# Moving weight preparation: expert weight groups two steps later in the first attention, q/k/v splits in three tile steps of the first expert stage

## The chip, the cores and the metric

The kernel runs on one core of a Trainium2 chip. The metric is the device time of one launch in microseconds (us); several runs are taken and their median is compared. Engines: PE (TensorE, matmuls and transposes), DVE (VectorE), ACT (ScalarE), POOL (GpSimd), SP (SyncE, which here issues DMAs). They run side by side and wait for each other on semaphores; each works through its own instructions in the order in which the program gives them.

## The reference

Eight sequences of 512 tokens with 128 features pass through two layers. Each layer is an attention and a mixture of eight experts, of which two serve each token, with a layer norm ahead of each and a residual sum behind:

```
x = x + attn_a(layernorm(x))      # one head, causal, q and k of width 64
x = x + experts(layernorm(x))
x = x + attn_b(layernorm(x))      # 16 heads, causal, weights Q, K, V, W
x = x + experts(layernorm(x))
experts: score = x @ Wg.T; for the two best experts e of a token:
         y += score_e * (silu(x @ W1_e.T) * (x @ W2_e.T)) @ W3_e.T
```

All of it is float32. The kernel multiplies in a faster mode (fp32r) in three passes over a high and a low part of each operand. So every weight must be **split** once: ACT copies it into a rounded `hi`, DVE subtracts to get `lo`. The expert weights W1, W2, W3 and the W of the second attention must also be transposed by PE on the way.

## The kernel before, in words

There are four stages, one after the other: `attention_a`, `experts` ("f1"), `attention_b`, `experts` ("f2"). Each has its own program block for each engine, and a block's engines start when those of the block before have ended.

**The first attention** is a loop over steps s = -1 to 10 in which each engine's `body(s)` works on several sequences: scores of sequence s, products of s-1, the sum into the tokens of s-2, and the routing of s-3. Routing means: ACT normalises the tokens (`route_apply`, into `a_r_rows`), PE turns them and scores the experts, DVE ranks the scores (`route_rank`), PE counts, and DVE works out a row for each token in a table sorted by expert (`route_place`, whose last result is `a_r_slot`). GpSimd then writes the normalised rows there with eight indirect DMAs for each sequence (`route_scatter`, L669). `route_apply` of sequence b reuses a buffer, so it waits until the scatters of b-2 have landed. Steps 0 to 7 hold attention work; 8 to 10 are the tail, in which only routing is left for the last sequences, with GpSimd's scatters.

In between, the steps prepare weights. 18 **groups** `("w", i)` of up to four 128x128 tiles cover W1 (0 to 5), W2 (6 to 11) and W3 (12 to 17); groups 5 and 11 have two tiles. `group(s, j)` gives each step three of them, one in its middle (j = 0) and two towards its end (j = 1, 2). For each, PE transposes the tiles into one of three PSUM banks of a ring (L891), ACT writes `w_hi` (L329), DVE `w_lo` (L335). The ring's banks are used in the order of the list `order`, together with the other work; a bank comes free when its last reader has read it. W3 is loaded over the raw W1, so SP waits until group 5 has been transposed (L830), and SP's loads of Q, K, V and W (L833 to L836) stand behind that in its queue. Behind DVE's group 5 a memset clears the padding for W3 (L1069).

W is permuted by DVE (L1132), turned by PE in two groups `("wb", i)` (L898) and split, ahead of everything else in step 10. Q, K and V need no turn: `direct_hi` (L982, ACT) and `direct_lo` (L1074, DVE) split each in one instruction of 1024 columns. ACT has q and k at the end of step 9 and v at the end of step 10; DVE has q at the end of step 9, k behind the shift of step 10, and v ahead of `route_place` in step 10.

**An expert stage** is a loop over tile steps s, with 71 tiles of 128 routed rows. In step s, PE turns tile s (L1216), does gate and up of tile s-1 (L81 to L83), down of s-4 (L1250, L1252) and turns the hidden rows of s-2 (L1238). PE's `turn(s)` waits for `f_xs_lo` of tile s-1, since there is one turn bank. ACT does `f_xs_hi` of s, silu of s-1, `f_hid_hi` of s-2. DVE does `f_dest` and `f_xs_lo` of s, `f_hidden` of s-1, the sum `f_y_sb` of s-4 and `f_hid_lo` of s-2. GpSimd scatters the results.

Of the kernel before, what the change touches and what calls it, by code (L numbers as in the profile page):

```python
# [12 lines left out]
NB, T, D = 8, 512, 128  # L13
# [715 lines left out]
def attention_a(nc, g, pl, ins):  # L729


    Q, K, V, W, W3 = ins[5], ins[6], ins[7], ins[8], ins[12]
    NG, PER = 18, 3

    turns = lambda b: [("turn", b, k) for k in range(len(PT_BANKS))]

    def group(s, j):

        return PER * (s - 3) + j if s >= 3 and 0 <= PER * (s - 3) + j < NG else None

    order = [("wg", 0)]
    for s in range(-1, NB + 3):
# [11 lines left out]
    with ExitStack() as ctx:  # L754
# [32 lines left out]
        n_veps_done = sem("n_veps_done")  # L787
        n_rstd_done = sem("n_rstd_done")
        n_xn_done = sem("n_xn_done")
        b_in = [sem(f"b_in{i}") for i in range(4)]  # L790
        b_hi_done = sem("b_hi_done")
        b_lo_done = sem("b_lo_done")
        perm_done = sem("perm_done")
        padded = sem("padded")
        qkv_raw = [raw[:] for raw in g.qkv_raw]
# [15 lines left out]
            return ([w_perm[:, (4 * i + k) * P:(4 * i + k + 1) * P] for k in range(4)],  # L811
                    [by_tile(part[:, i * 4 * P:(i + 1) * 4 * P]) for part in g.b_w])

        def direct(i):

            hi, lo = (part[:].rearrange("p (h q) -> p h q", h=NH) for part in (g.b_q, g.b_k, g.b_v)[i])
            return qkv_raw[i].rearrange("p q h -> p h q"), (1.0 / 128, 1.0, 1.0)[i], hi, lo

        in_tiles = lambda count: lambda bank: bank[:, 0:count * P].rearrange("p (k w) -> p k w", w=P)
        block = ctx.enter_context(nc.Block())  # L820

        @block.sync
        def _(sp):
            sp.wait_ge(blank_set, 1)
            for c in range(NB):
                wait(sp, blanked[c % 2], c // 2 * NE * 16)
                for e in range(NE):
                    sp.dma_start(g.x_sorted[e * CAP + c * T:e * CAP + c * T + T, :].rearrange("(p r) c -> p (r c)", p=P),
                                 blank[:]).then_inc(blanked[c % 2], 16)
            ring_filled(sp, rg, ("w", 5))  # L830
            sp.dma_start(w3_raw.rearrange("p (e h) -> p e h", e=NE)[:, :, 0:EH],
                         W3.rearrange("e d h -> d e h")).then_inc(g.f_in[3], 16)
            ring_filled(sp, rg, ("v", 3))  # L833
            for i, w in enumerate((Q, K, V)):
                sp.dma_start(qkv_raw[i], w.rearrange("q d h -> d q h")).then_inc(b_in[i], 16)
            sp.dma_start(qkv_raw[3], W).then_inc(b_in[3], 16)  # L836
            for i in range(2):
                sp.wait_ge(blanked[i], NB // 2 * NE * 16)

# [134 lines left out]
        def _(act):  # L974
# [1 line left out]
                tiles, parts = weight_group(i)  # L976
                split_hi(nc, act, rg, ("w", i), parts[0], in_tiles(len(tiles)))

            def direct_hi(i):
                raw, scale, hi, lo = direct(i)  # L980
                act.wait_ge(b_in[i], 16)
                nc.scalar.activation(hi, raw, ACT.Copy, scale=scale).then_inc(b_hi_done, 1)  # L982

            def body(s):
                if s == NB + 2:
                    for i in range(2):
# [34 lines left out]
                        weights_hi(group(s, j))  # L1021
                if live(s):
                    head_transposed_hi(nc, act, rg, turns(s), pt, 0)
                if s == NB + 1:
                    direct_hi(0)
                    direct_hi(1)
                if s == NB + 2:
                    direct_hi(2)

            split_hi(nc, act, rg, ("wg", 0), g.wg[:], lambda bank: bank[:, 0:NE])  # L1030
            for s in range(-1, NB + 3):
# [3 lines left out]
        def _(dve):  # L1035
# [32 lines left out]
                if i == 5:  # L1068
                    nc.vector.memset(w3_raw.rearrange("p (e h) -> p e h", e=NE)[:, :, EH:HW], 0.0).then_inc(padded, 1)  # L1069

            def direct_lo(i):
                raw, scale, hi, lo = direct(i)
                dve.wait_ge(b_hi_done, i + 1)
                nc.vector.scalar_tensor_tensor(lo, raw, scale, hi.bitcast(F32), ALU.mult,  # L1074
                                               ALU.subtract).then_inc(b_lo_done, 1)

            def body(s):
                if s == NB + 2:
                    for i in range(2):
# [5 lines left out]
                    head_transposed_lo(nc, dve, rg, turns(s - 1), pt, 1)  # L1085
                if live(s - 3):
                    shift(nc, dve, g, rt.m, s - 3)
                if s == NB + 2:
                    direct_lo(1)
                if live(s - 1):  # L1090
                    head_transposed_lo(nc, dve, rg, turns(s - 1), pt, 2)
                if live(s):
# [27 lines left out]
                    nc.vector.tensor_tensor(y_lo[:], pv_bank[:], y_hi[:].bitcast(F32), ALU.subtract).then_inc(y_lo_done, 1)  # L1120
                if live(s):
                    split_lo(nc, dve, rg, ("v", s), v_parts[1], v_parts[0], v_bank)
                if s == NB + 2:
                    direct_lo(2)
                if live(s - 3):
                    route_place(nc, dve, g, rt, rg, s - 3)
                for j in (1, 2):
                    if group(s, j) is not None:
                        weights_lo(group(s, j))
                if s == NB + 1:  # L1130
                    dve.wait_ge(b_in[3], 16)
                    nc.vector.tensor_scalar(w_perm.rearrange("p (h v) -> p h v", h=NH),  # L1132
                                            qkv_raw[3].rearrange("p v h -> p h v"), 1.0 / NH, None,
                                            ALU.mult).then_inc(perm_done, 1)
                    direct_lo(0)

            for s in range(-1, NB + 3):
                body(s)
# [4 lines left out]
def experts(nc, g, name, pl, out=None):  # L1143


    NX, NY = 8, 4
    with ExitStack() as ctx:
        sb = lambda n, s, d: ctx.enter_context(nc.sbuf_tensor(f"{name}_{n}", s, d))
        pb = lambda n: ctx.enter_context(nc.psum_tensor(f"{name}_{n}", [P, 512], F32))
# [31 lines left out]
        if out is not None:  # L1181
            yc_in = [sem(f"yc_in{b}") for b in range(NB)]
            yc_summed = sem("yc_summed")
            summing = sem("summing")
            added = sem("added")
            stored = sem("stored")
        block = ctx.enter_context(nc.Block())

        @block.sync
# [79 lines left out]
        @block.scalar  # L1269
        def _(act):  # L1270
            for s in range(NT + 2):
                if s < NT:
                    act.wait_ge(xs_turned, s + 1)
                    wait(act, up_full, s - 2)
                    nc.scalar.activation(xs_parts[s % 3][0][:], turn_bank[:, 0:P], ACT.Copy).then_inc(xs_hi_done, 1)
                i = s - 1
                if 0 <= i < NT:
                    act.wait_ge(gate_full, i + 1)
                    wait(act, hidden_done, i - 1)
                    nc.scalar.activation(act_gate[i % 2][:], gate_bank[i % 2][:, 0:EH], ACT.Silu).then_inc(silu_done, 1)  # L1280
                i = s - 2
                if 0 <= i < NT:
                    act.wait_ge(hid_turned, i + 1)
                    wait(act, y_full, i - 2)
                    nc.scalar.activation(hid_parts[i % 3][0][:], hid_bank[i % 2][:, 0:HW], ACT.Copy).then_inc(hid_hi_done, 1)  # L1285
            if out is not None:
                for b in range(NB):
                    act.wait_ge(added, b + 1)
                    act.dma_start(out[b * T:b * T + T, :].rearrange("(t p) d -> p t d", p=P),
                                  g.x_tok[:, b * QT:b * QT + QT, :]).then_inc(stored, 16)  # L1290

        @block.vector
        def _(dve):
            dve.wait_ge(pl.table_done, 2)
            dve.wait_ge(cleared, 4)
            for s in range(NT + 4):
# [21 lines left out]
                if 0 <= i < NT:  # L1318
                    dve.wait_ge(hid_hi_done, i + 1)
                    hi, lo = hid_parts[i % 3]  # L1320
                    nc.vector.tensor_tensor(lo[:], hid_bank[i % 2][:, 0:HW], hi[:].bitcast(F32),  # L1321
                                            ALU.subtract).then_inc(hid_lo_done, 1)
            if out is not None:
                for b in range(NB):
                    rows = g.x_tok[:, b * QT:b * QT + QT, :]
# [425 lines left out]
def build(nc, ins, out):  # L1751
    g = Shared()
    g.spent = []
    with ExitStack() as ctx:
# [29 lines left out]
        with ExitStack() as half:  # L1784
            pl = Plan(nc, half, "f1_p")
            with ExitStack() as first:
# [11 lines left out]
                loaded = lambda n: g.spent.append(first.enter_context(nc.semaphore(n))) or g.spent[-1]  # L1798
                g.x_in = [loaded(f"x_in{b}") for b in range(NB)]
                g.f_in = [loaded(f"f_in{i}") for i in range(4)]  # L1800
                prepare(nc, g, ins)
                attention_a(nc, g, pl, ins)
            experts(nc, g, "f1", pl)
        with ExitStack() as half:
            pl = Plan(nc, half, "f2_p")
            attention_b(nc, g, pl)
# [23 lines left out]
```

## Time and profile before

| | us |
|---|---|
| median of 3 runs | 1430.75 (1430.30 to 1431.39) |
| profiled execution | 1429.68 |
| its span, first to last instruction | 1427.9 |
| first attention, to its last scatter | 169.34 |
| first load of the first expert stage | 175.99 |
| first expert stage, PE's first to last matmul | 177.84 to 338.9 |
| PE busy over the span | 1186.9 (83%) |
| DVE busy | 1097.3 (77%) |
| ACT busy | 949.1 (66%) |
| POOL busy | 762.3 (53%) |

A share over the whole span is a mean over four stages with different limits; each stage has to be read by itself. In a timeline row the first number is the start and the second the duration in us, then come engine, line, operation and output<-inputs; brackets give the idle time of the engine ahead of it and what ended it. `xs` is a tile of routed rows, `a_r_...` belongs to the routing of the first attention, `wb_...` to the weights of the second.

### The profile page before, as it was taken

How to read it: one execution, taken by the hardware profiler on the slowest of the kernel's cores; microseconds unless marked ns; L12 is line 12 of the kernel's file. 1: busy time of each engine (PE TensorE's matmuls, PEld its weight loads, DVE VectorE, ACT ScalarE, POOL GpSimd, SP SyncE). 2: the span in 40 equal slices, each digit the busy share in tenths (PEclk: the TensorE clock that was granted, in tenths of full speed). 3: DMA queues.
4: the chain of work that ended last, by engine and by line, in shares of the span. 5: the costliest groups of instructions: out<-in, count | busy, mean ns of one | idle time of the engine just before them, and what ended most of it. 6: DMA issues, size and time to landing. Idle time of an engine off the chain costs nothing. (4 is left out here: it accounts for less than half of the span.)

```text
span 1427.9 us, 28006 instructions
## 1 busy us (share of the span) xinstructions
PE 1186.9 (83%) x7865; PEld 1018.0 (71%) x7865; DVE 1097.3 (77%) x2819; ACT 949.1 (66%) x2522; POOL 762.3 (53%) x949
## 2 busy tenths in 40 slices
PE   4886299994588989989989899889999895399992
PEld 3776199994477777777777777777777774299991
DVE  5998477774387888888888888888888784377873
ACT  4666144442488888888888888888888884244440
POOL 2367634443154555765765765756766655244443
PEclk9988599997799999999999999999999998599996
DMA  9991122221465555665565555665556551122216
GB/s 279 355 137 42 37 61 62 61 57 29 103 147 129 124 127 125 141 148 119 131 143 134 136 127 125 142 146 121 128 127 137 134 126 33 33 62 61 61 50 183
DMA packets 122658, 165.15 MB, mean 116 GB/s; under 512 B 40164, under 2 KB 84079, under 8 KB 122512
## 3 DMA queue, kind: packets, MB, share of 16 engines
q1 hardware_dynamic: 109648, 144.34, 43.1%
q0 software_dynamic: 8640, 16.93, 3.9%
q10 hardware_dynamic: 4224, 2.10, 0.5%
q8 instruction: 71, 1.16, 0.3%
q14 instruction: 75, 0.61, 0.1%
HBM read 26.59 MB, written 36.96 MB: 45 GB/s over the span
## 5 line engine op out<-in xcount | busy, mean ns | idle before, releaser
L1504 POOL TENSOR_TENSOR b_probs<-b_probs,b_recip 128x128 f32<-128x128 f32 (+3 forms) x512 | 352.2, 717 | 301.3 <-DVE b_recip L1737 301.3
L335 DVE TENSOR_TENSOR b_pt_lo<-b_ring,b_pt_hi 128x512 fp32r<-128x512 f32 (+1 forms) x384 | 229.8, 599 | 107.7 <-ACT b_pt_hi L329 105.6
L460 ACT ACTIVATE b_probs<-b_s_bank,b_neg_max 128x256 f32<-128x256 f32 (+3 forms) x512 | 266.3, 531 | 48.2 <-DVE b_neg_max L452 48.1
L1342 POOL DMA_INDIRECT y_rows<-f_y_sb,f_dest x142 | 139.2, 980 | 191.7 <-DVE f_y_sb L1315 186.4
L452 DVE TENSOR_REDUCE b_neg_max<-b_s_bank 128x1 f32<-128x256 f32 (+3 forms) x512 | 219.1, 477 | 11.4 <-PE b_s_bank L444 11.3
L1552 PE MATMUL b_s_bank<-b_stack 128*128 128x256 f32 (+3 forms) x1024 | 208.8, 339 | 15.3 <-DMA b_stack<-b_qk 8.0
L329 ACT ACTIVATE b_pt_hi<-b_ring 128x512 fp32r<-128x512 f32 (+1 forms) x384 | 205.0, 534 | 16.0 <-PE b_ring L400 12.8
L400 PE MATMUL b_ring<-ident,b_probs 128*128 128x128 f32 x1280 | 191.6, 281 | 16.0 <-DVE b_qk L335 15.1
L469 PE MATMUL b_pv_bank<-b_pt_hi,b_v 128*128 128x512 f32 (+3 forms) x512 | 161.4, 327 | 46.8 <-DVE b_pt_lo L335 46.6
L1285 ACT ACTIVATE f_hid_hi<-f_hid_bank 128x384 fp32r<-128x384 f32 x142 | 69.8, 491 | 157.9 <-PE f_hid_bank L1238 157.9
L400 PEld LDWEIGHTS b_ring<-ident,b_probs 128*128 128x128 f32 x1280 | 141.0, 142 | 44.9 <-DVE b_qk L335 24.5
L1552 PEld LDWEIGHTS b_s_bank<-b_stack 128*128 128x128 f32 x1024 | 139.6, 191 | 26.7 <-ACT b_probs L460 10.9
L469 PE MATMUL b_pv_bank<-b_pt_lo,b_v 128*128 128x512 f32 (+3 forms) x512 | 146.5, 323 | 0.0
L469 PEld LDWEIGHTS b_pv_bank<-b_pt_hi,b_v 128*128 128x128 f32 x512 | 96.7, 189 | 65.8 <-DVE b_pt_lo L335 57.8
L1321 DVE TENSOR_TENSOR f_hid_lo<-f_hid_bank,f_hid_hi 128x384 fp32r<-128x384 f32 x142 | 79.2, 558 | 59.3 <-ACT f_hid_hi L1285 59.2
L1250 PE MATMUL f_y_bank<-w,f_hid_hi 128*128 x426 | 115.8, 340 | 3.6 <-DVE f_y_sb L1315 2.9
L460 ACT ACTIVATION_READ_ACCUMULATOR b_probs<-b_s_bank,b_neg_max 128x1 f32 x512 | 107.6, 210 | 0.0
L469 PEld LDWEIGHTS b_pv_bank<-b_pt_lo,b_v 128*128 128x128 f32 x512 | 97.0, 190 | 7.7
L329 ACT ACTIVATE b_qk<-b_ring 128x512 fp32r<-128x512 f32 x128 | 73.1, 594 | 36.9 <-DMA b_stack<-b_qk 25.1
L1250 PEld LDWEIGHTS f_y_bank<-w,f_hid_hi 128*128 128x128 f32 x426 | 79.9, 187 | 24.2 <-issue 19.0
L1252 PE MATMUL f_y_bank<-w,f_hid_lo 128*128 x426 | 94.9, 223 | 0.0
L1743 DVE TENSOR_TENSOR b_y<-b_pv_bank,b_y 64x512 f32<-64x512 f32 x128 | 87.4, 683 | 4.2 <-ACT b_y L1664 2.2
(305 smaller groups left out, 2954.4 us busy)
## 6 DMA issues: line engine op xcount, KB each, us to landing
b_stack<-b_qk SPq DMA_DIRECT2D x128, 384.0 KB, 5.0
b_stack<-b_qk SPq DMA_DIRECT2D x128, 256.0 KB, 4.8
x_sorted<-a_blank SPq DMA_DIRECT2D x64, 260.0 KB, 5.7
b_stack<-b_qk SPq DMA_DIRECT2D x128, 128.0 KB, 5.0
f_xs<-x_sorted SPq DMA_DIRECT2D x142, 65.0 KB, 1.9
b_yc<-y_rows SPq DMA_DIRECT2D x16, 256.0 KB, 4.5
f_yc<-y_rows SPq DMA_DIRECT2D x16, 256.0 KB, 5.2
y_rows<-f_y_sb,f_dest POOLq DMA_INDIRECT x142
```

Source lines behind the costliest of these rows:

```text
L329: nc.scalar.activation(dst, src(rg.of(key)), ACT.Copy).then_inc(rg.hi_done, 1)
L335: nc.vector.tensor_tensor(dst, src(rg.of(key)), hi.bitcast(F32), ALU.subtract).then_inc(rg.lo_done, 1)
L400: last = nc.tensor.transpose(rg.of(keys[k])[:, to:to + P], probs[:, P_AT[i] + j * P:P_AT[i] + j * P + P], ident[:])
L452: nc.vector.tensor_reduce(sc.neg_max[:, i:i + 1], s_tile(sc, i), AX.X, ALU.max, negate=True).then_inc(sc.max_done, 1)
L460: nc.scalar.activation(probs[:, P_AT[i]:P_AT[i] + (i + 1) * P], s_tile(sc, i), ACT.Exp, bias=sc.neg_max[:, i:i + 1], accum_out=sums[:, i:i ...
L469: last = nc.tensor.matmul(pv_bank[:, j * P:T], v_at(j), pt[part][:, PT_AT[j]:PT_AT[j] + T - j * P], start=(j == 0 and part == 0), stop=(j ...
L1250: nc.tensor.matmul(y_bank[:, 0:2 * P], hi[:, c * P:c * P + P], w3[:, bass.ds(at, 2 * P)], start=c == 0, stop=False)
L1252: last = nc.tensor.matmul(y_bank[:, 0:P], lo[:, c * P:c * P + P], w3[:, bass.ds(at, P)], start=False, stop=c == HC - 1)
L1342: nc.gpsimd.indirect_dma_start(out=g.y_rows, out_offset=bass.IndirectOffsetOnAxis(dest[:, i:i + 1], 0), in_=y_sb[i % NY][:], in_offset=Non ...
L1504: nc.gpsimd.tensor_tensor(part, part, recip[:, i:i + 1].to_broadcast([P, (i + 1) * P]), ALU.mult).then_inc(probs_done, 1)
L1552: nc.tensor.matmul(s_tile(sc, i), stack[u % 2][:, 0, i * P:i * P + P], stack[u % 2][:, part, 0:(i + 1) * P], start=(i == S_GROUPS[group][0 ...
L1743: nc.vector.tensor_tensor(y[row:row + KD, :], pv_bank[0:KD, :], y[row:row + KD, :], ALU.add).then_inc(y_done, 1)
```

## The change

`group(s, j)` starts at step 5 instead of 3, so the groups stand in steps 5 to 10, the last nine of them in the tail. The splits of Q, K and V leave the first attention and stand at the end of tile steps 20, 35 and 50 of the first expert stage, on ACT and on DVE; DVE's waits for ACT's. The block of that stage moves into the scope in which the raw Q, K and V are kept, and the semaphores of their loads become shared.

```diff
-    NG, PER = 18, 3
+    NG, PER, SINCE = 18, 3, 5
...
-        return PER * (s - 3) + j if s >= 3 and 0 <= PER * (s - 3) + j < NG else None
+        return PER * (s - SINCE) + j if s >= SINCE and PER * (s - SINCE) + j < NG else None
...
-                if s == NB + 1:
-                    direct_hi(0)
-                    direct_hi(1)
-                if s == NB + 2:
-                    direct_hi(2)
...
-                if s == NB + 2:
-                    direct_lo(1)
...
-                if s == NB + 2:
-                    direct_lo(2)
...
-                    direct_lo(0)
...
+    SPLIT_AT = {20: 0, 35: 1, 50: 2}
...
+                if out is None and s in SPLIT_AT:
+                    raw, scale, hi, lo = direct(SPLIT_AT[s])
+                    act.wait_ge(g.b_in[SPLIT_AT[s]], 16)
+                    nc.scalar.activation(hi, raw, ACT.Copy, scale=scale).then_inc(b_hi_done, 1)
...
+                if out is None and s in SPLIT_AT:
+                    raw, scale, hi, lo = direct(SPLIT_AT[s])
+                    dve.wait_ge(b_hi_done, SPLIT_AT[s] + 1)
+                    nc.vector.scalar_tensor_tensor(lo, raw, scale, hi.bitcast(F32), ALU.mult,
+                                                   ALU.subtract).then_inc(b_lo_done, 1)
...
-            experts(nc, g, "f1", pl)
+                experts(nc, g, "f1", pl)
```

DVE's order from the slots of sequence 6 (end of step 9) into step 10, in the kernel before (`a_probs<-w_raw` is the permute of W, `a_r_m_shift` the shift of sequence 7):

```order
L657 TENSOR_REDUCE a_r_slot<-a_r_of_place 128x8
L1132 TENSOR_SCALAR a_probs<-w_raw 128x1024
L1074 SCALAR_TENSOR_TENSOR wb_q_lo<-q_raw,wb_q_hi 128x1024
L335 TENSOR_TENSOR wb_w_lo<-a_ring,wb_w_hi 128x512 x2
L381 SCALAR_TENSOR_TENSOR a_r_m_shift<-a_r_m_mv,a_r_m_rstd 128x4
L1074 SCALAR_TENSOR_TENSOR wb_k_lo<-k_raw,wb_k_hi 128x1024
```

The same place on DVE in the changed kernel (`w` is W3 of the experts, groups 13 and 14, then 15):

```order
L657 TENSOR_REDUCE a_r_slot<-a_r_of_place 128x8
L335 TENSOR_TENSOR w<-a_ring,w 128x4x128 x2
L1104 TENSOR_SCALAR a_probs<-w_raw 128x1024
L335 TENSOR_TENSOR wb_w_lo<-a_ring,wb_w_hi 128x512 x2
L381 SCALAR_TENSOR_TENSOR a_r_m_shift<-a_r_m_mv,a_r_m_rstd 128x4
L335 TENSOR_TENSOR w<-a_ring,w 128x4x128
```

Two w groups now stand between the slots and the permute, the q and k splits are gone, and group 15 stands behind the shift.

DVE's order in the first expert stage at tile step 20 of the kernel before, from `f_hidden` of tile 19:

```order
L1309 SCALAR_TENSOR_TENSOR f_hidden<-f_act_gate,f_xs,f_up_bank 128x352
L1315 TENSOR_REDUCE f_y_sb<-f_y_bank 128x128
L1321 TENSOR_TENSOR f_hid_lo<-f_hid_bank,f_hid_hi 128x384
L1299 COPY_PREDICATED f_dest<-f_p_valid,f_xs 128x1
L1303 TENSOR_TENSOR f_xs_lo<-f_turn_bank,f_xs_hi 128x128
```

The same place on DVE in the changed kernel:

```order
L1294 SCALAR_TENSOR_TENSOR f_hidden<-f_act_gate,f_xs,f_up_bank 128x352
L1300 TENSOR_REDUCE f_y_sb<-f_y_bank 128x128
L1306 TENSOR_TENSOR f_hid_lo<-f_hid_bank,f_hid_hi 128x384
L1311 SCALAR_TENSOR_TENSOR wb_q_lo<-q_raw,wb_q_hi 128x1024
L1284 COPY_PREDICATED f_dest<-f_p_valid,f_xs 128x1
L1288 TENSOR_TENSOR f_xs_lo<-f_turn_bank,f_xs_hi 128x128
```

The split of q stands between `f_hid_lo` of one step and `f_dest` and `f_xs_lo` of the next; on ACT its hi part stands likewise between `f_hid_hi` and the next `f_xs_hi`.

## Rows read from the trace of the kernel before

**Rows 1.** Busy time by stretch: us, engines with instruction counts, granted clock, DMA share, GB/s.
```profile
184.00:332.00 148.00, 147.39 (x1080) 137.38 (x1079) 117.58 (x338) 72.03 (x204) 64.67 (x66) 1.00 0.23 58
...
58.50:61.00 2.50, 0.29 (x6) 0.23 (x6) 2.36 (x8) 1.21 (x4) 2.08 (x3) 0.99 1.06 376
61.00:64.20 3.20, 3.20 (x15) 2.96 (x16) 2.89 (x11) 1.49 (x3) 0.41 (x1) 0.50 1.06 378
...
92.70:98.30 5.60, 5.60 (x26) 4.94 (x27) 5.17 (x18) 2.66 (x5) 4.55 (x5) 0.50 1.36 127
```

**Rows 2.** Timeline of GpSimd in the first attention: start, duration, instruction, idle time before.
```profile
110.55 1.03 POOL L669 DMA_INDIRECT x_sorted<-a_r_rows,a_r_slot  x1 [4.36 <-DVE a_r_slot L657]
...
122.59 1.03 POOL L669 DMA_INDIRECT x_sorted<-a_r_rows,a_r_slot  x1 [1.01 <-DVE a_r_slot L657]
...
144.69 1.83 POOL L375 TENSOR_TENSOR a_r_m_rstd<-a_r_m_veps,minus_half 128x4 f32<-128x4 f32 x1
...
154.92 1.63 POOL L555 COPY a_r_rows<-dest 128x8 int32<-128x8 int32 x1
...
159.27 0.96 POOL L669 DMA_INDIRECT x_sorted<-a_r_rows,a_r_slot  x1 [0.31 <-issue]
```

**Rows 3.** Timeline of DVE, end of step 3 and in step 5.
```profile
62.76 0.69 DVE L335 TENSOR_TENSOR w_lo<-a_ring,w_hi 128x512 fp32r<-128x512 f32 x1
...
64.29 1.11 DVE L1062 TENSOR_SCALAR a_n_xn<-x_tok,a_n_mv,a_n_rstd 128x128 f32<-128x128 f32 x4
...
83.19 0.69 DVE L335 TENSOR_TENSOR xn_lo<-a_ring,xn_hi 128x512 fp32r<-128x512 f32 x1 [0.47 <-ACT xn_hi L329]
```

**Rows 4.** Timeline of DVE, slots of sequence 3, then steps 9 and 10.
```profile
109.52 0.21 DVE L657 TENSOR_REDUCE a_r_slot<-a_r_of_place 128x8 int32<-128x64 f32 x1
...
142.81 1.01 DVE L1132 TENSOR_SCALAR a_probs<-w_raw 128x1024 f32<-128x1024 f32 x1
...
147.12 0.15 DVE L381 SCALAR_TENSOR_TENSOR a_r_m_shift<-a_r_m_mv,a_r_m_rstd 128x4 f32<-128x4 f32 x1
...
157.15 0.21 DVE L657 TENSOR_REDUCE a_r_slot<-a_r_of_place 128x8 int32<-128x64 f32 x1
```

**Rows 5.** Timeline of SP's DMA queue: the loads of W3 and of W.
```profile
78.44 0.39 SPq L831 DMA_DIRECT2D f_raw<-in_L_ffn_W_dram  x1
...
96.60 6.51 SPq L836 DMA_DIRECT2D w_raw<-in_L_attn_b_W_dram  x1
```

**Rows 6.** DMA issues, 99 to 101 us, then 128 to 134: median us to landing last.
```profile
x_sorted<-a_r_rows,a_r_slot POOLq DMA_INDIRECT x2, 4.8
...
x_sorted<-a_r_rows,a_r_slot POOLq DMA_INDIRECT x5, 2.5
```

**Rows 7.** Timeline of ACT: the normalised rows of sequence 6.
```profile
134.27 1.65 ACT L388 ACTIVATE a_r_rows<-x_tok,a_r_m_shift,a_r_m_rstd 128x128 f32<-128x128 f32 x4 [1.41 <-DMA x_sorted<-a_r_rows,a_r_slot]
```

**Rows 8.** Timeline of PE: counts of sequence 6, turns of the permuted W.
```profile
141.69 0.25 PE L624 MATMUL a_ring<-a_r_taken,ones_bf 128*128 128x32 bf16 x4
143.87 1.97 PE L898 MATMUL a_ring<-ident,a_probs 128*128 128x128 f32 x8 [1.93 <-DVE a_probs L1132]
```

**Rows 9.** Groups by line, ACT then DVE, the splits of q: busy us, mean ns.
```profile
L982 ACT ACTIVATE wb_q_hi<-q_raw 128x1024 fp32r<-128x1024 f32 x1 | 1.9, 1921 | 0.0
...
L1074 DVE SCALAR_TENSOR_TENSOR wb_q_lo<-q_raw,wb_q_hi 128x1024 fp32r<-128x1024 f32 x1 | 1.9, 1909 | 0.0
```

**Rows 10.** Timeline of all engines at tile step 20 of the first expert stage.
```profile
223.06 0.49 ACT L1285 ACTIVATE f_hid_hi<-f_hid_bank 128x384 fp32r<-128x384 f32 x1 [1.03 <-PE f_hid_bank L1238]
...
223.44 0.27 ACT L1275 ACTIVATE f_xs_hi<-f_turn_bank 128x128 fp32r<-128x128 f32 x1
...
223.58 0.56 DVE L1321 TENSOR_TENSOR f_hid_lo<-f_hid_bank,f_hid_hi 128x384 fp32r<-128x384 f32 x1 [0.39 <-ACT f_hid_hi L1285]
...
224.18 0.28 DVE L1303 TENSOR_TENSOR f_xs_lo<-f_turn_bank,f_xs_hi 128x128 fp32r<-128x128 f32 x1
...
225.07 0.27 PE L1216 MATMUL f_turn_bank<-ident,f_xs 128*128 128x128 f32 x1
```

More of the change, by code:

```diff
@@ L789, in attention_a @@
         n_xn_done = sem("n_xn_done")
-        b_in = [sem(f"b_in{i}") for i in range(4)]
-        b_hi_done = sem("b_hi_done")
-        b_lo_done = sem("b_lo_done")
         perm_done = sem("perm_done")
@@ L812, in perm_group @@
                     [by_tile(part[:, i * 4 * P:(i + 1) * 4 * P]) for part in g.b_w])
-        def direct(i):
-            hi, lo = (part[:].rearrange("p (h q) -> p h q", h=NH) for part in (g.b_q, g.b_k, g.b_v)[i])
-            return qkv_raw[i].rearrange("p q h -> p h q"), (1.0 / 128, 1.0, 1.0)[i], hi, lo
         in_tiles = lambda count: lambda bank: bank[:, 0:count * P].rearrange("p (k w) -> p k w", w=P)
@@ L834, in _ @@
             for i, w in enumerate((Q, K, V)):
-                sp.dma_start(qkv_raw[i], w.rearrange("q d h -> d q h")).then_inc(b_in[i], 16)
-            sp.dma_start(qkv_raw[3], W).then_inc(b_in[3], 16)
+                sp.dma_start(qkv_raw[i], w.rearrange("q d h -> d q h")).then_inc(g.b_in[i], 16)
+            sp.dma_start(qkv_raw[3], W).then_inc(g.b_in[3], 16)
             for i in range(2):
@@ L977, in weights_hi @@
                 split_hi(nc, act, rg, ("w", i), parts[0], in_tiles(len(tiles)))
[L979 to L982, printed above, removed]
             def body(s):
@@ L1069, in weights_lo @@
                     nc.vector.memset(w3_raw.rearrange("p (e h) -> p e h", e=NE)[:, :, EH:HW], 0.0).then_inc(padded, 1)
[L1071 to L1075, printed above, removed]
             def body(s):
@@ L1130, in body @@
                 if s == NB + 1:
-                    dve.wait_ge(b_in[3], 16)
+                    dve.wait_ge(g.b_in[3], 16)
                     nc.vector.tensor_scalar(w_perm.rearrange("p (h v) -> p h v", h=NH),
@@ L1186, in experts, with direct @@
             stored = sem("stored")
+        if out is None:
+            b_hi_done = sem("b_hi_done")
+            b_lo_done = sem("b_lo_done")
+        def direct(i):
+            hi, lo = (part[:].rearrange("p (h q) -> p h q", h=NH) for part in (g.b_q, g.b_k, g.b_v)[i])
+            return g.qkv_raw[i][:].rearrange("p q h -> p h q"), (1.0 / 128, 1.0, 1.0)[i], hi, lo
         block = ctx.enter_context(nc.Block())
@@ L1800, in build @@
                 g.f_in = [loaded(f"f_in{i}") for i in range(4)]
+                g.b_in = [loaded(f"b_in{i}") for i in range(4)]
                 prepare(nc, g, ins)
                 attention_a(nc, g, pl, ins)
-            experts(nc, g, "f1", pl)
+                experts(nc, g, "f1", pl)
         with ExitStack() as half:
```

## The prediction, made before the changed kernel ran

> **What bounds the kernel now.** I read the stages first, in the busy times by stretch [rows 1]: in the first expert stage PE is busy 147.39 of 148 us at a granted clock of 1.00, VectorE (DVE) 117.58, ScalarE (ACT) 72.03. The reader sees a stage bound by PE, in which DVE has 30 us of idle time in all. Next the timeline of GpSimd (POOL) in the first attention [rows 2]: it issues 64 indirect DMAs, eight for each sequence, each with 0.96 us and 0.30 us of issue time after it. It waits for DVE's `a_r_slot` until 110.55 (4.36 us) and until 122.59 (1.01 us); from there no idle stretch is over 0.31 us. The last sequence's scatters start at 159.27 and, at 1.26 us each, end at 169.34. The experts start behind them, so the tail of the attention ends with GpSimd. Then DVE, which feeds it: in steps 3 and 4 it works almost without a gap [rows 3]; in steps 9 and 10 it sets when the last sequence's slots exist [rows 4]. Last, one tile step of the expert stage [rows 10].
>
> **The front: w groups out of steps 3 and 4.** DVE loses a pair and a single split in each. The pair in step 3 occupies 62.76 to 64.29, 1.53 us [rows 3]; each single counts about 0.6 (0.69 less the overlap with its neighbour); the pair in step 4, one of half width, with the memset behind it, about 1.2. That is 3.9 us. PE and ACT lose the matching transposes and copies, which here only fed DVE. What is late next is `xn_hi`: DVE already waits 0.47 us for it at 83.19 [rows 3], and I leave 0.3 us of the gain to that wait. The memset (0.2) comes back in step 6. So DVE's slots, and with them GpSimd's dense stretch, come 3.4 us earlier: 122.59 becomes 119.2.
>
> **The tail: q, k and v splits out.** GpSimd's instructions are stretched while one of these splits runs on DVE: the power at 144.69 takes 1.83 us, of which 0.8 is stretch, a scatter near 148 loses as much, and the copy at 154.92 takes 1.63, of which 1.4 is stretch [rows 2]. That is 3.0 us, and it goes. (The permute of W stretches a scatter too; it stays.) If nothing else became late, the attention would end 3.4 + 3.0 = 6.4 us earlier. That is one bound.
>
> What is late next is the last sequence's slots. Today they are ready at 157.36 [rows 4], from DVE's end to GpSimd's start it takes 0.8 us (the slots for 110.55 were ready at 109.73), and GpSimd takes them up at 159.27: 1.1 us of slack. Four things move that moment.
> - The front: -3.4.
> - The weight loads. SP waits with W3 for w group 5, and Q, K, V and W stand behind it in SP's queue. Before, W3 is issued at 78.44 and W at 96.60 [rows 5]. Group 5 now stands where group 11 stood, so W3 is issued near 106 and W near 124, and its transfer lasts to about 134. Scatters issued beside W took 4.8 us to land, in the quiet stretch 2.5 [rows 6]. ACT's normalised rows of sequence 6 wait for the scatters of sequence 4 (a wait of 1.41 us until 134.27 now [rows 7]): +2.1.
> - Step 9: two more w groups now stand ahead of the permute. PE turns eight tiles in about 1.97 us at the half clock [rows 8], ACT follows with 0.6 (its time for such a copy) and DVE with 0.69; PE starts behind its counts (141.94), 0.9 us ahead of the slots, so the second group leaves DVE 2.4 to 2.5 us behind the slots. Then come the permute, its two turns and splits and the shift of sequence 7, 4.3 us from 142.81 to 147.12 as now [rows 4], since the q split only filled a wait there: +2.5.
> - Step 10: the v split leaves the gap between rank and place (1.87 us, of which 0.3 turn into a wait for PE's counts): -1.5. The w group ahead of `scores` is hidden under PE's half-clock turn, the two behind `place` delay only the plan, which is ready long before GpSimd's end.
>
> Sum: 157.36 - 3.4 + 2.1 + 2.5 - 1.5 = 157.1, plus 0.8: GpSimd starts the last sequence at 157.9 instead of 159.27. **The attention ends 1.4 us earlier.** The other bounds: 3.5 if the landings cost nothing, 6.4 as above, and about 0 or a small loss if the landings reach their worst. I take 1.4, because the landing beside W is a measured row.
>
> **The expert steps 20, 35 and 50.** Nothing like this is in the trace, so I lay the split's durations, 1.92 us on ACT and 1.91 on DVE [rows 9], onto tile step 20 [rows 10]. ACT's `f_hid_hi` starts at 223.06, its next instruction at 223.44. There the hi part now runs, to 225.36. DVE has done `f_hid_lo` (223.58) and must wait for it: two engines' work stands end to end, not side by side. The lo part runs from 225.4 to 227.3; behind it on DVE are `f_dest` and `f_xs_lo` of tile 21, which moves from 224.18 to about 227.3. PE's turn of tile 22 waits for that in order, at 225.07 before; the slack was 0.5 us (224.46 plus 0.1 of signal). New start: about 227.7. So **PE stands 2.65 us**, and behind this turn the whole gate, up and down work of the tile is queued. Nothing gives it back, for PE bounds the stage: DVE's 30 us of slack are 0.4 us in each tile, and they shorten DVE's backlog, not PE's. One tile later DVE is in time again (the hidden, sum and lo work of tiles 19 to 21 fits under PE's 2.2 us), so each split costs once. Three times 2.65: +7.9. Bounds: 0 if the slack covered all, 3 x 3.2 = 9.6 if there were none.
>
> **The clock.** After a stretch of 2.5 us in which PE worked 0.29 us, its granted clock was 0.50, which is 1.2 of 2.4 GHz, for 3.2 busy us; in another place for 5.6 us [rows 1]. A PE that stood 2.6 us should fall alike. At half the clock 3.2 us do 1.6 us of work; some of the stretch may lie in the pause, so I take 1.5 for each split: +4.5. Bounds: 0 and 3 x 2.8 = 8.4. The Trainium skill (page "TensorE: Matmul & The Clock Gate", section "HAM oscillation — how this bites in real kernels") warns of idle gaps longer than the ones forecast here; by it this term is 0 and the time 1437.3. The stretch above speaks against it, so this is a rival below.
>
> **Sum.** -1.4 + 7.9 + 4.5 = +11.0 us. The profiled execution took 1429.68 us (span 1427.9), so 1440.7; it lies 1.07 us below the median of the runs, 1430.75, so for a median 1441.8.
>
> **Rivals.**
> - *The clock stays.* Pauses cost 7.9 us and no more: 1430.75 - 1.4 + 7.9 = 1437.3. For it: the pauses are single, with full work before and behind. Against it: [rows 1]. Chance 0.12.
> - *The slots are no longer late and the clock stays.* GpSimd keeps the whole 6.4 us (weight loads and scatters don't meet, or the permute is not in the way): 1430.75 - 6.4 + 7.9 = 1432.3, no change that can be measured. Against it: the order of DVE in steps 9 and 10 puts two w groups ahead of the permute. Chance 0.06.
> - *The expert stage swallows the splits.* DVE's 30 us and ACT's 76 us of idle time are three and thirteen times the 9.9 and 5.8 us that the splits would occupy there, waits included. If PE's turn did not stand directly behind `f_xs_lo`, or the tile pipeline held one tile in reserve, nothing would be lost, and the time would be 1430.75 - 1.4 to 1430.75 - 6.4, that is 1424.4 to 1429.4: faster. It decides from a slack of 3.2 us between `f_xs_lo` and PE's next turn; the trace shows 0.5 [rows 10]. Chance 0.08.
>
> **How the numbers follow.** The forecast (pauses and the lower clock) has 0.72, its own range 1438 to 1446. The rest, 0.02, is slower still: the attention gains nothing and the clock stays low for 5.6 us each time, 1430.75 + 7.9 + 8.4 = 1447. The range 1435 to 1446.5 leaves out the swallowed splits, most of the second rival and the worst case. A change of 0.2% (2.9 us) is about what can be told from none. Faster: the third rival, 0.07 of it beyond 2.9 us. Same: its rest and the second rival, 0.07. Slower: 0.86.
>
> **What would show it.** In the profile after, GpSimd's wait for DVE's slots of the last sequence, which is not there now, of about 4 us; the last scatter ending near 168; and three idle stretches of PE of about 2.6 us in the first expert stage, released by `f_xs_lo`, each followed by some 3 us at 0.50 of the clock. The forecast is wrong if PE shows no such pause at tiles 22, 37 and 52, or if the scatters' landing does not rise above 2.5 us while W is loaded and the attention ends 5 us or more earlier.

## The result, and the profile after

The changed kernel takes 1441.3 us (median of 9 runs, 1437.04 to 1444.53), the kernel before 1430.94 (10 runs, 1427.68 to 1434.09). The ratio is 1.0074, 95% interval 1.006 to 1.0089: slower by 8.6 to 12.7 us. The forecast was 1441.8, 11.0 us slower. The profiled execution took 1438.29 us, with a span of 1436.5 at a mean granted clock of 0.934.

First the busy time by stretch: the window of [rows 1], then the first of three new pauses and the stretch behind it (columns as there).

```profile
184.00:332.00 148.00, 139.90 (x990) 130.63 (x990) 113.37 (x313) 71.33 (x189) 59.63 (x61) 0.97 0.21 55
223.70:226.30 2.60, 0.00 (x0) 0.00 (x0) 2.26 (x4) 1.21 (x4) 0.00 (x0) 0.94 0.08 25
226.40:229.60 3.20, 3.20 (x14) 3.13 (x15) 2.03 (x6) 0.74 (x2) 0.98 (x1) 0.53 0.14 40
```

PE is busy 139.90 of 148 us where it was busy 147.39, and runs 990 matmuls in the window instead of 1080. In the pause it does nothing for 2.60 us; for the next 3.2 us the granted clock is 0.53, near the lower of its two levels, 1.2 of 2.4 GHz. Behind the second and the third pause it is 0.52 and 0.57 for as long.

The timeline at tile step 20, in which the split of q stands; it answers [rows 10].

```profile
221.63 0.49 ACT L1266 ACTIVATE f_hid_hi<-f_hid_bank 128x384 fp32r<-128x384 f32 x1 [1.16 <-PE f_hid_bank L1219]
222.02 1.99 ACT L1270 ACTIVATE wb_q_hi<-q_raw 128x1024 fp32r<-128x1024 f32 x1
222.16 0.56 DVE L1306 TENSOR_TENSOR f_hid_lo<-f_hid_bank,f_hid_hi 128x384 fp32r<-128x384 f32 x1 [0.45 <-ACT f_hid_hi L1266]
...
224.04 1.89 DVE L1311 SCALAR_TENSOR_TENSOR wb_q_lo<-q_raw,wb_q_hi 128x1024 fp32r<-128x1024 f32 x1 [1.32 <-ACT wb_q_hi L1270]
...
225.96 0.29 DVE L1288 TENSOR_TENSOR f_xs_lo<-f_turn_bank,f_xs_hi 128x128 fp32r<-128x128 f32 x1
...
226.39 0.45 PE L1197 MATMUL f_turn_bank<-ident,f_xs 128*128 128x128 f32 x1 [2.71 <-DVE f_xs_lo L1288]
...
263.37 0.33 PE L1197 MATMUL f_turn_bank<-ident,f_xs 128*128 128x128 f32 x1 [2.59 <-DVE f_xs_lo L1288]
...
300.51 0.30 PE L1197 MATMUL f_turn_bank<-ident,f_xs 128*128 128x128 f32 x1 [2.44 <-DVE f_xs_lo L1288]
```

ACT's hi part stands first, 1.99 us; DVE waits 1.32 us for it, then does the lo part, 1.89 us; only then come `f_dest` and `f_xs_lo`, and PE's turn of tile 22 has waited 2.71 us. The rows at 263.37 and 300.51 are the turns of tiles 37 and 52.

GpSimd in the first attention, answering [rows 2]:

```profile
108.18 1.03 POOL L669 DMA_INDIRECT x_sorted<-a_r_rows,a_r_slot  x1 [4.37 <-DVE a_r_slot L657]
...
120.28 1.03 POOL L669 DMA_INDIRECT x_sorted<-a_r_rows,a_r_slot  x1 [1.06 <-DVE a_r_slot L657]
...
141.74 1.05 POOL L375 TENSOR_TENSOR a_r_m_rstd<-a_r_m_veps,minus_half 128x4 f32<-128x4 f32 x1
...
150.73 0.21 POOL L555 COPY a_r_rows<-dest 128x8 int32<-128x8 int32 x1
...
158.49 0.95 POOL L669 DMA_INDIRECT x_sorted<-a_r_rows,a_r_slot  x1 [5.14 <-DVE a_r_slot L657]
...
167.31 0.96 POOL L669 DMA_INDIRECT x_sorted<-a_r_rows,a_r_slot  x1 [0.30 <-issue]
```

The power and the copy are no longer stretched (1.05 and 0.21 us instead of 1.83 and 1.63), but there is a new wait of 5.14 us for the last sequence's slots. DVE, which makes them, answering [rows 4]:

```profile
107.15 0.21 DVE L657 TENSOR_REDUCE a_r_slot<-a_r_of_place 128x8 int32<-128x64 f32 x1
...
144.49 1.08 DVE L1104 TENSOR_SCALAR a_probs<-w_raw 128x1024 f32<-128x1024 f32 x1
...
148.87 0.15 DVE L381 SCALAR_TENSOR_TENSOR a_r_m_shift<-a_r_m_mv,a_r_m_rstd 128x4 f32<-128x4 f32 x1
...
157.47 0.21 DVE L657 TENSOR_REDUCE a_r_slot<-a_r_of_place 128x8 int32<-128x64 f32 x1
```

ACT's rows of sequence 6, which wait for the scatters of sequence 4, answering [rows 7], then the landings of scatters issued in 119 to 125 and in 134 to 140 us, answering [rows 6]:

```profile
133.75 1.65 ACT L388 ACTIVATE a_r_rows<-x_tok,a_r_m_shift,a_r_m_rstd 128x128 f32<-128x128 f32 x4 [3.33 <-DMA x_sorted<-a_r_rows,a_r_slot]
```

```profile
x_sorted<-a_r_rows,a_r_slot POOLq DMA_INDIRECT x4, 4.2
...
x_sorted<-a_r_rows,a_r_slot POOLq DMA_INDIRECT x6, 2.3
```

The loads of [rows 5] are issued at 107.38 (W3) and 125.57 (W). From 107 to 130 us scatters take 4.2 to 6.1 us to land (medians of stretches of 5 to 6 us); 2.3 to 2.4 in those stretches before.

**Three measures for what follows.** The length of the first expert stage, from PE's turn of tile 0 to that of tile 70, is 330.05 - 177.84 = 152.21 us before and 341.24 - 176.83 = 164.41 after: +12.2. In the attention, DVE's slots of sequence 3 mark the start of GpSimd's dense stretch (109.52 before, 107.15 after), and the start of the last scatter marks its end (168.38 and 167.31). The span itself is a poorer measure: from the first stage's turn 70 to the second stage's turn 0 the code is the same in nine of the twelve kernels here, but that stretch took from 906.9 to 911.2 us in their profiled executions (910.38 before, 907.53 after). In the other three the splits stand in this stretch, behind the tile loop, and it took 911.1 to 914.9.

### The profile page after: what moved, and what is told of

It reads as the page before. It is cut to its first block and busy times, and to the rows that moved or that the text cites. A ratio compares the mean times of both kernels' runs of the same rounds, so it can differ in the third digit from the quotient of the medians.

```text
span 1436.5 us, 28004 instructions
## 1 busy us (share of the span) xinstructions
PE 1194.6 (83%) x7865; PEld 1024.2 (71%) x7865; DVE 1098.3 (76%) x2819; ACT 950.3 (66%) x2522; POOL 758.8 (53%) x949
```

## Experiments: where the splits stand in the expert stage

The theory: a split in a tile step costs because ACT's and DVE's parts stand end to end in front of `f_xs_lo`, for which PE waits, and because PE's clock falls behind the pause. The rivals: the pause alone costs and the clock doesn't matter; or the loss sits elsewhere, in the attention.

**All three splits behind the tile loop** (ACT's three hi parts, then DVE's three lo parts, while the last scatters of the experts still run):

```
-                if out is None and s in SPLIT_AT:
-                    raw, scale, hi, lo = direct(SPLIT_AT[s])
+            if out is None:
+                for i in range(3):
+                    raw, scale, hi, lo = direct(i)
...
```

> The changed kernel with the three splits taken out of tile steps 20, 35 and 50 and put behind the tile loop of the same stage, where ACT and DVE wait some 14 to 20 us for the next stage. My theory (the three steps cost 12.2 us, of which 7.7 are pauses of PE and 4.5 the lower clock behind them; the attention gives back about 1): no pause of PE at tiles 22, 37 and 52, no stretch at the lower clock in the tile loop, first to last turn again near 152.2 us, and a time near 1429 to 1430, 11 to 12 us under the changed kernel and 0.5 to 2 under the kernel before (up to 1 us is lost if DVE's splits stretch GpSimd's last scatter). Rival A (the loss lies in the attention's tail or in moved memory): 1437 or more. Rival B (only the pauses cost, the clock's loss is made up elsewhere): 1433 to 1434.

Measured: 1429.29 us, ratio 0.9989 (0.9974 to 1.0005). The stage takes 328.94 - 177.09 = 151.85 us. So the whole loss of the change is made by the three places in the loop; without them what is left is 1.6 us of gain, which can't be told from none. The place behind the loop isn't free either. The last scatter of the stage and the load that follows it, in the kernel before and then in this one:

```profile
340.09 0.98 POOL L1342 DMA_INDIRECT y_rows<-f_y_sb,f_dest  x1 [0.62 <-issue]
...
347.17 0.94 SPq L1460 DMA_DIRECT2D b_yc<-y_rows  x2
```

```profile
338.14 1.88 DVE L1313 SCALAR_TENSOR_TENSOR wb_q_lo<-q_raw,wb_q_hi 128x1024 fp32r<-128x1024 f32 x1
...
339.00 1.84 POOL L1334 DMA_INDIRECT y_rows<-f_y_sb,f_dest  x1 [0.63 <-issue]
...
346.94 0.95 SPq L1452 DMA_DIRECT2D b_yc<-y_rows  x2
```

Beside DVE's lo parts the last scatter takes 1.84 us instead of 0.98, and the next stage's first load is issued 18.00 us behind turn 70 instead of 17.12. So about 0.9 us is lost there, as the expectation allowed; the other two kernels with the splits behind the loop show the same (1.83 and 1.84 us).

**The lo part one tile step later than its hi part:**

```
-                if out is None and s in SPLIT_AT:
+                if out is None and s - 1 in SPLIT_AT:
...
```

> The changed kernel with DVE's part of each split one tile step later (21, 36, 51) and ACT's where it was. Theory: 1.3 us of each pause was DVE waiting for ACT with its own queue behind it; so the pauses fall from 2.6 to about 1.3 us (1.9 of DVE's work less the slack of 0.5), 3.9 us less in all, 1437.4 if the clock falls behind them as before. If pauses of 1.3 us leave the clock alone, another 4.5 less: 1433. Both are open; the trace shows a pause of 1.19 us in the second attention with the lower clock behind it and others of 1.1 to 1.4 without. Rival (DVE's 1.9 us alone make the pause, the wait for ACT was hidden): pauses stay at 2.6 us, 1441.

Measured: 1438.24 us, ratio 1.0046 (1.0031 to 1.0061). PE's turns around the first split, and the busy time of the stretches of both waits:

```profile
224.62 0.30 PE L1197 MATMUL f_turn_bank<-ident,f_xs 128*128 128x128 f32 x1 [0.94 <-DVE f_xs_lo L1288]
228.27 0.30 PE L1197 MATMUL f_turn_bank<-ident,f_xs 128*128 128x128 f32 x1 [0.95 <-DVE f_xs_lo L1288]
```

```profile
222.20:224.60 2.40, 1.49 (x12) 1.19 (x11) 0.92 (x4) 2.40 (x4) 0.98 (x1) 1.00 0.21 55
224.60:228.30 3.70, 2.72 (x17) 2.15 (x17) 3.70 (x7) 1.52 (x4) 2.02 (x1) 1.00 0.07 18
```

One pause of 2.7 us has become two of 0.94 and 0.95, and the granted clock stays at 1.00 through both. The stage takes 337.15 - 176.12 = 161.03 us, 8.8 more than before instead of 12.2. The six waits sum to 5.6 us; the other 3.2 stand in no idle row of PE (where they are, the 24 pieces below show). With the clock up the expectation was 1433, so it missed by 5 us: it had one pause of 1.3 us for each split, and there are two that cost 2.94 together. The lower clock is gone from the trace, and the stage is 3.4 us shorter; the intervals of the two times just touch. The part that the two engines' work makes is not gone.

**Smaller pieces**, always with the lo part one step later: 6 pieces of 512 columns every 8 steps from 16 on, 12 of 256 every 4 steps from 16, 24 of 128 every 2 steps from 14. The edit for 12 pieces:

```
-    SPLIT_AT = {20: 0, 35: 1, 50: 2}
+    PIECES = 4
+    SPLIT_AT = {16 + 4 * k: k for k in range(3 * PIECES)}
...
```

> The changed kernel with each split cut into two of 512 columns, six steps (16, 24, ... 56), DVE's part one step behind ACT's. Theory: DVE's half takes about 1.0 us, 0.5 more than the slack ahead of PE's turn: six pauses of about 0.5 us, no fall of the clock, 3 us in all: 1432. Rival (the pause is not a matter of the slack but of the split as such, e.g. of the memory or of GpSimd held up): six pauses of more than 1 us, 1436 or more. Rival 2 (short pauses lower the clock as well): 1436 to 1441.

> The changed kernel with each split cut into four of 256 columns, twelve steps (16, 20, ... 60), DVE's part one step behind ACT's. Theory: DVE's quarter takes about 0.5 us, as much as the slack: pauses of 0.1 us or less, no fall of the clock, 0 to 1 us in all: 1429 to 1430. Rival (each split costs something fixed): twelve pauses, more than with halves, 1433 or more.

> The three splits in 24 pieces of 128 columns, one in every second tile step from 14 on, the lo part one step after its hi part. A piece of 256 columns took 0.59 us on DVE and cost the stage 0.34 us (turn 0 to turn 70 in 156.26 us, 4.05 more than before), though no idle row of PE above 0.3 us was behind it; DVE's idle time ahead of f_hid_lo is 0.4 us in a tile. Theory A, slack: a piece costs only what it has beyond that idle time; a piece of 128 columns, some 0.35 us, fits, the stage stays within 1 us of 152.2 and the time is 1.0 to 2 us below before. Theory B, in proportion: every piece delays PE by a good half of its length, whatever its size; 24 x 0.35 x 0.57 = 4.8 us, the stage takes 157 us and the time is about 3.5 us above before.

Each ratio is to the kernel before as timed beside that kernel; the times themselves come from several series.

| pieces | DVE us each | stage us | against 152.21 | for each piece | time us | ratio |
|---|---|---|---|---|---|---|
| 3, same step (the change) | 1.89 | 164.41 | +12.2 | 4.07 | 1441.3 | 1.0074 (1.006 to 1.0089) |
| 3, lo a step later | 1.9 | 161.03 | +8.8 | 2.94 | 1438.24 | 1.0046 (1.0031 to 1.0061) |
| 6 | 1.03 | 158.33 | +6.1 | 1.02 | 1434.5 | 1.0029 (1.0019 to 1.0039) |
| 12 | 0.59 | 156.26 | +4.05 | 0.34 | 1434.03 | 1.0021 (1.0011 to 1.003) |
| 24 | 0.37 | 157.13 | +4.9 | 0.20 | 1434.31 | 1.0016 (1.0006 to 1.0026) |

My expectations for 6 and 12 pieces were too low, by 2.5 and about 4 us: I had let a piece cost only what it has beyond DVE's idle 0.4 us in a tile. The run with 24 pieces was made to settle that, and it bears out the other theory: a piece of 0.37 us, shorter than the idle time, still costs 0.20. The trace with 24 pieces lists no wait of PE behind them, and yet the tile interval at a piece is about 2.5 us and the one between two pieces 2.06, where 2.17 is the mean before. DVE's groups in 190 to 320 us (busy us, mean ns | idle us before), in the kernel before and then with 24 pieces:

```profile
L1321 DVE TENSOR_TENSOR f_hid_lo<-f_hid_bank,f_hid_hi 128x384 fp32r<-128x384 f32 x59 | 32.9, 558 | 25.1 <-ACT f_hid_hi L1285 25.1
L1315 DVE TENSOR_REDUCE f_y_sb<-f_y_bank 128x128 f32<-128x256 f32 x60 | 25.4, 423 | 1.4 <-PE f_y_bank L1252 0.4
```

```profile
L1309 DVE TENSOR_TENSOR f_hid_lo<-f_hid_bank,f_hid_hi 128x384 fp32r<-128x384 f32 x57 | 31.8, 558 | 16.5 <-ACT f_hid_hi L1269 14.7
L1303 DVE TENSOR_REDUCE f_y_sb<-f_y_bank 128x128 f32<-128x256 f32 x58 | 24.4, 421 | 4.7 <-PE f_y_bank L1236 4.5
...
L1314 DVE SCALAR_TENSOR_TENSOR wb_v_lo<-v_raw,wb_v_hi 128x128 fp32r<-128x128 f32 x8 | 2.9, 367 | 0.0
```

DVE's idle time ahead of `f_hid_lo` has fallen by 8.6 us, about the 8.7 of the 24 pieces; but its idle time ahead of `f_y_sb`, which waits for PE, has grown by 3.3. So about 5 of the 8.7 us went into idle time, and the rest came back as waiting for a PE that is late itself. That fits a wait that is part of the loop from DVE over PE and ACT back to DVE: what is put there delays the next tile.

The starts of PE's rows show where a piece delays it, although no idle time is listed: the rows of matmuls overlap, so that a wait of some 0.2 us leaves no gap. Two tiles of the kernel with 24 pieces, the second behind a piece:

```profile
249.51 0.28 DVE L1291 TENSOR_TENSOR f_xs_lo<-f_turn_bank,f_xs_hi 128x128 fp32r<-128x128 f32 x1
...
250.70 0.27 PE L1200 MATMUL f_turn_bank<-ident,f_xs 128*128 128x128 f32 x1
250.73 0.41 PE L81 MATMUL f_gate_bank<-w_hi,f_xs_hi 128*128 x1
...
251.90 0.37 DVE L1314 SCALAR_TENSOR_TENSOR wb_k_lo<-k_raw,wb_k_hi 128x128 fp32r<-128x128 f32 x1
...
252.30 0.29 DVE L1291 TENSOR_TENSOR f_xs_lo<-f_turn_bank,f_xs_hi 128x128 fp32r<-128x128 f32 x1
...
252.76 0.28 PE L1200 MATMUL f_turn_bank<-ident,f_xs 128*128 128x128 f32 x1
...
252.96 0.42 PE L81 MATMUL f_gate_bank<-w_hi,f_xs_hi 128*128 x1
```

Without a piece `f_xs_lo` ends 0.91 us ahead of the turn, and the first gate matmul starts 0.03 us behind the turn. Behind a piece the turn starts 0.17 us after `f_xs_lo` has ended and the gate matmul 0.20 us after the turn; so it is in every tile behind a piece that I compared, from tile 21 to 61, within 0.05 us. In those tiles the first matmul of the down work also starts 0.35 us behind the last one of the up work instead of 0.16; what holds it there no row shows. With whole lo parts a step later the starts shift in the same two places. These shifts and the pauses, read from start to start against the kernel before, add up to 8.9 us; the stage is 8.8 longer.

## Experiments: what the later w groups are worth

**The splits in the tile steps, the groups where they stood**, and **the groups where they stood, the splits behind the loop** (the edit of the first experiment as well):

```
-    NG, PER, SINCE = 18, 3, 5
+    NG, PER, SINCE = 18, 3, 3
```

> The changed kernel with the w groups back in steps 3 to 8 (SINCE = 3), so that only the splits have moved. Theory: the expert steps cost 12.2 us as in the changed kernel. In the attention the slots of the last sequence were ready 1.1 us early in the kernel before; without the v split ahead of the place they come 1.5 us earlier, and GpSimd loses 3.0 us of stretch, so its last eight scatters start 2.5 to 3 us earlier: the attention ends 2.5 us earlier, the time is 1430.9 + 12.2 - 2.5 = 1440.6, within 1 us of the changed kernel. Rival (moving the groups is what makes the gain in the attention): its end as in the kernel before, 1443. Rival 2 (the groups in the tail cost much): 1437.

> The w groups stand in the steps in which they stood before (from step 3), and the three splits stand behind the tile loop of the first expert stage. If the later groups are worth what the attention's end shows (last scatter 167.99 with groups from step 3 against 167.31 and 166.97 with groups from step 5), this is 0.7 to 1 us slower than the same kernel with later groups (1.8 us below before), so 0.5 to 1.5 us below before. The rival: the groups are worth nothing, or the landing beside the loads takes back more than the front gives, and this kernel is as fast as or faster than that one, 2 to 3 us below before; then its last scatter starts at 167 or earlier.

Measured: 1441.51 us, ratio 1.008 (1.0067 to 1.0093), and 1430.58 us, ratio 0.9989 (0.9979 to 0.9999). With either place of the splits the groups make no difference in the time that can be told: 1.008 against 1.0074, 0.9989 against 0.9989. That is the rival of the second expectation, and as it said the last scatter starts ahead of 167, at 164.72; the first expectation, that the attention ends 2.5 us earlier, is not met in its own kernel (0.39), but in the other one (3.66). Moving the groups alone, with the splits left in the attention, wasn't tried: the raw W1 and W3 lie in the memory in which the parts of q, k and v are written, so these can't be written before the last group is turned.

The attention in all the profiled executions (DVE's slots of sequences 3 and 7, GpSimd's wait for the latter, the start of the last scatter, and that less the slots of sequence 3):

| kernel | slots 3 | slots 7 | wait | last scatter | less slots 3 |
|---|---|---|---|---|---|
| before | 109.52 | 157.15 | - | 168.38 | 58.86 |
| splits moved, groups as before: two executions | 110.75, 108.50 | 158.10, 154.83 | 0.82 each | 167.99, 164.72 | 57.24, 56.22 |
| both moved: six executions, means | 106.58 | 157.13 | 3.95 to 5.14 | 166.98 | 60.40 |
| loads early | 104.96 | 152.56 | 2.34 | 162.41 | 57.45 |
| permute first | 106.50 | 154.77 | 3.06 | 164.62 | 58.12 |
| all together | 105.65 | 151.31 | - | 161.16 | 55.51 |

The later groups bring the slots of sequence 3 forward by 3.0 us (from a mean of 109.59 over three executions to 106.58), and lengthen what follows by 3.7 (from 56.73 to 60.40). Gain and loss cancel, as far as these few executions tell.

## Experiments: what takes the front's gain back

**The loads of W, q, k and v ahead of SP's wait for w group 5:**

```
+            ring_filled(sp, rg, ("v", 3))
+            sp.dma_start(qkv_raw[3], W).then_inc(g.b_in[3], 16)
+            for i, w in enumerate((Q, K, V)):
+                sp.dma_start(qkv_raw[i], w.rearrange("q d h -> d q h")).then_inc(g.b_in[i], 16)
             ring_filled(sp, rg, ("w", 5))
...
-            ring_filled(sp, rg, ("v", 3))
-            for i, w in enumerate((Q, K, V)):
...
-            sp.dma_start(qkv_raw[3], W).then_inc(g.b_in[3], 16)
```

> The changed kernel with SP's loads of W, Q, K and V ahead of its wait for w group 5, so that they run some 40 us earlier and only W3 stays behind that wait. Theory: the scatters of sequence 4 land in 2.5 us again instead of 4.7, ACT's wait for them at step 9 (3.33 us in the changed kernel) falls by about 2, the last slots and the attention's end come 2 us earlier: 1439.3. Rival (the w groups and the permute on DVE alone set the last slots): the attention's end moves by less than 0.5 us, 1441.

**DVE's permute of W ahead of the lo parts of the two w groups in front of it:**

```
-                for j in (1, 2):
-                    if group(s, j) is not None:
-                        weights_lo(group(s, j))
...
+                for j in (1, 2):
+                    if group(s, j) is not None:
+                        weights_lo(group(s, j))
```

(the lines move from ahead of the permute to behind it)

> The changed kernel with DVE's permute of W ahead of the lo parts of groups 13 and 14 in step 9. Theory: the permute runs in the gap in which DVE now waits for group 13 (0.67 us idle), PE turns the permuted tiles right behind group 14, and the shift of the last sequence comes 1.5 to 2 us earlier; so do the last slots and the attention's end: 1439.5. Rival (the landing of the scatters sets the last slots): less than 0.5 us, 1441.

Measured: 1439.39 us, ratio 1.0077 (1.0064 to 1.009), and 1439.66 us, ratio 1.0068 (1.0053 to 1.0083). Neither ratio can be told from the change's 1.0074, so the times don't show the gain of about 2 us that both expectations forecast. The traces, of one execution each, tell more. GpSimd in the kernel with early loads, then in the one with the permute first:

```profile
153.57 0.95 POOL L669 DMA_INDIRECT x_sorted<-a_r_rows,a_r_slot  x1 [2.34 <-DVE a_r_slot L657]
...
162.41 0.96 POOL L669 DMA_INDIRECT x_sorted<-a_r_rows,a_r_slot  x1 [0.31 <-issue]
```

```profile
155.79 0.95 POOL L669 DMA_INDIRECT x_sorted<-a_r_rows,a_r_slot  x1 [3.06 <-DVE a_r_slot L657]
...
164.62 0.96 POOL L669 DMA_INDIRECT x_sorted<-a_r_rows,a_r_slot  x1 [0.30 <-issue]
```

With early loads (K and V are issued at 65.67 and 77.80) scatters of 113 to 119 us land in 2.4 us instead of 5.5 (4.2 still in 107 to 113, beside W3), and the stretch behind the slots of sequence 3 is 2.95 us shorter than the mean of the six; with the permute first it is 2.3 shorter. Both values lie outside the range of the six, 60.04 to 61.20, and both last scatters outside theirs, 166.30 to 168.27. So in the attention both causes are at work, each for about the price that the prediction gave it; that either alone makes the kernel faster is not shown.

**All together**: splits behind the loop, early loads, the permute first, and in step 10 the shift and the normalised rows of sequence 7 ahead of the W splits on DVE and ACT.

```
 (step 10, on ACT and on DVE: moved from ahead of the shift or apply to behind it)
                 if s == NB + 2:
                     for i in range(2):
                         split_hi(nc, act, rg, ("wb", i), perm_group(i)[1][0], in_tiles(4))
```

> The splits behind the tile loop, the loads early, the permute ahead of groups 13 and 14, and in step 10 the shift and the normalised rows of the last sequence ahead of the splits of W on DVE and ACT. Theory: the expert steps cost nothing, and GpSimd, which waited 5.14 us for the last slots in the changed kernel, waits for them no longer; the attention ends about 5 to 6 us earlier than in the kernel before: 1425, faster than both kernels. Rival (the next wait, the landing of the scatters of sequence 5 or PE's half clock in step 10, takes most of it): 1428 to 1429.

Measured: 1426.16 us, ratio 0.9977 (0.9965 to 0.9989): faster than both kernels, 1.6 to 5.0 us below before. That is less than the 5 to 6 us that were expected, and the rival, 1428 to 1429, can't be ruled out by the time. About 0.9 us stays behind at the stage's last scatter, as in the first experiment. GpSimd no longer waits for slots behind sequence 4:

```profile
118.76 1.03 POOL L669 DMA_INDIRECT x_sorted<-a_r_rows,a_r_slot  x1 [1.04 <-DVE a_r_slot L657]
...
139.13 1.59 POOL L669 DMA_INDIRECT x_sorted<-a_r_rows,a_r_slot  x1 [0.30 <-DVE a_r_slot L657]
...
161.16 0.95 POOL L669 DMA_INDIRECT x_sorted<-a_r_rows,a_r_slot  x1 [0.30 <-issue]
```

## Why the prediction was right

- **The three pauses.** Forecast 2.65 us each, 7.9 in all; measured 2.71, 2.59 and 2.44, 7.74 in all, at tiles 22, 37 and 52 and released by `f_xs_lo`. The order was laid onto the timeline of a tile step, and the durations held: 1.99 and 1.89 us against 1.92 and 1.91. The slack of 0.5 us was oversized. In tiles 14 to 65 of the kernel before, the first gate matmul starts 0.62 us behind the end of `f_xs_lo` in the mean; where PE waits for `f_xs_lo`, it starts 0.37 us behind it. So some 0.25 us are free, and pieces shorter than the forecast's slack still cost time.
- **The clock.** Forecast 3 x 1.5 = 4.5. The intervals from the turn behind each pause to the next are 3.53, 3.78 and 3.71 us, where 2.17 is usual: 4.5 more. The granted clock says about the same: 3.2 us at 0.53, 0.52 and 0.57 lose 1.50, 1.54 and 1.38, 4.4 in all. With the pauses that makes the stage's 12.2. The rival in which the clock stays fell: the clock did fall behind pauses of 2.4 to 2.7 us, and stayed up behind those of 0.95. The Trainium skill (page "TensorE: Matmul & The Clock Gate", section "HAM oscillation — how this bites in real kernels") speaks of longer gaps; by it the clock would have stayed here, and the measurement decides against that.
- **The swallowed splits.** This rival fell: in the stage's 30 us of idle DVE time no place that was tried was free; even a piece of 0.37 us cost 0.20.
- **The front.** Forecast -3.4; -2.37 in the one profiled execution, -3.0 in the means. The 0.4 us by which the means miss the forecast lie within the executions' spread (slots of sequence 3 from 105.77 to 107.41 with the later groups). The wait for `xn_hi` that I counted as next is there, at most 0.62 us.
- **The stretches.** Forecast 3.0 us gone. The power and the copy did shrink by 0.78 and 1.42, but the gain behind the slots of sequence 3 was 1.6 and 2.6 us in the two kernels that moved only the splits; a wait of 0.82 us for the last slots is part of that stretch.
- **What is late next.** Forecast: the last slots ready at 157.1, GpSimd's start at 157.9, a wait of about 4 us. Measured 157.68 (157.47 plus 0.21), 158.49 and 5.14 us in the profiled execution, and 157.34 for the slots in the mean of six. From DVE's end to GpSimd's start it takes 0.81 us, as forecast. The landing was priced at +2.1 and its removal gave 2.95; the two groups ahead of the permute at +2.5, and the permute in front of them gave 2.3. The landing is thus undersized by some 0.8: I took 4.8 us beside W, and the scatters beside K and V took 4.2 to 6.1. The -1.5 for the v split was not tried by itself. With the front, the landing and the permute as measured, the sum gives 157.36 - 3.0 + 2.95 + 2.3 - 1.5 = 158.1, 0.8 later than the mean of six; so a term that wasn't tried gave more than forecast, and that the slots came nearly on time is partly luck.
- **The attention's end.** Forecast 1.4 us earlier. The last scatter starts 1.07 earlier in the profiled execution, 1.4 in the mean of six; before has one execution, so this agreement is partly luck.
- **The sum.** Forecast +11.0, measured 8.6 to 12.7. The profiled execution itself is only 8.6 us longer, because the stretch between the two expert stages, which the change does not touch, was 2.85 us shorter in it.

## What to carry to other kernels

Idle time of an engine inside a loop over tiles is not free room: before putting work there, see whether the idle time is a wait inside the chain from engine to engine, since then even a piece shorter than the wait delays the next tile. Work that nothing needs soon belongs behind the loop, where another engine drains (here it still cost some 0.9 us, because DVE's splits stretched GpSimd's last scatter), and a split of which one half waits for the other should not have both halves in one step. When weight groups are moved, follow the queue of loads that waits for them: here the front's 3.0 us came back as slower landings and a later permute.

## What the runs showed of the hardware

- In the changed kernel a pause of PE of 2.4 to 2.7 us was followed each time by 3.2 us at 0.52 to 0.57 of the clock, which cost 1.4 to 1.5 us; two pauses of 0.95 us with 2.7 us of work between them left the clock at 1.00.
- While SP loaded q, k, v and W, an indirect scatter took 4.2 to 6.1 us to land (medians of stretches) instead of 2.3 to 2.5. The loads of q, k and v move 512 KB each and take 13.0, 18.5 and 14.5 us to land.
- A split on DVE with both inputs in SBUF stretched GpSimd's power from 1.05 to 1.83 us and its copy from 0.21 to 1.63. The Trainium skill (page "SBUF — State Buffer", section "Who interferes with whom") says that a DVE instruction with two SBUF inputs contends with a GpSimd instruction that reads SBUF; the trace agrees. An indirect scatter is stretched as well: the last one of the expert stage took 1.84 us instead of 0.98 beside such splits.
